# Splitting cross-attention queries with tokens on partitions, stacking them on TensorE, and cutting GpSimd's weight operations into pieces

### What is the reference?

```python
x = layernorm(x + self_attention(x))            # x: (16, 112, 256), its own norm inside
# cross-attention: 16 heads of 16 features, context (16, 375, 192)
q = (x @ xWq + bq).reshape(B, 112, 16, 16).transpose(0, 2, 1, 3)
k = (ctx @ xWk + bk) ...; v = (ctx @ xWv + bv) ...
attn = softmax(clip(q @ k.T * 0.25, -1e4, 1e4)) # uniform where anything is NaN
x = layernorm(x + (attn @ v) @ xWo + bo)
# feed-forward, FF = 704
quant = lambda a: nearest_fp4(a / scale) * scale # scale = max|a| over 16 values / 6
h = silu(quant(x) @ quant(w_gate).T) * (quant(x) @ quant(w_up).T)
x = layernorm(x + quant(h) @ quant(w_down).T)
```

### What was edited?

The queries are projected with tokens on partitions (the bias enters as a matmul of a row of ones with the bias row), into one PSUM bank for each sequence. ScalarE writes the high part and its copies, VectorE the middle and low parts, into `qslots`: for each token and head six slots of 16 features. TensorE turns the 96 columns of each head, and VectorE and ScalarE copy the turned rows into `qst`. The six query transfers are gone. The order of the slots is changed so that keys and queries agree. The second sequence's query turns stand between the first score matmuls; 12 and 2 warming matmuls ahead of and between the scores and twice 3 around the turns of x1 are removed, as their place is taken by other work. The load of scan pieces 3 to 9 stands behind both key stacks. GpSimd's operations on 128x1408 weights are issued as four of 128x352 each (`CUTS = 4`), and its part of the key split as two. On VectorE the weight-scale steps stand elsewhere: the wait for the first weight load is behind the moments of the self-attention norm, and the first weight grid of GpSimd waits for steps that come behind that norm. The self-attention outputs and x1 use a PSUM bank for each sequence.

```diff
...
-TERMS = [(0, 3), (1, 2), (2, 1)]
-ROWS = HD * sum(n for _, n in TERMS)
+KEY_PARTS, QUERY_PARTS = (0, 0, 1, 0, 2, 1), (0, 1, 0, 2, 0, 1)
+SLOTS = len(KEY_PARTS)
+ROWS = HD * SLOTS
...
-        qparts, qrest = sb("qparts", [128, 3, DK, T], BF16), hT
+        qslots = sb("qslots", [N, NB, H, SLOTS, HD], BF16)
+        qrest = hs
...
+        q_at = (bank[0][0:N, 0:D], bank[2][0:N, 0:D])
+
+        def turned_query_bank(b, half):
+            return bank[(1, 3)[half]] if b == 0 else bank[4 + half]
...
             for b in range(NB):
-                row = 0
-                for part, times in TERMS:
+                for part in range(3):
                     if part == 0:
                         sp.wait_ge(keys_hi, DK * (b + 1))
                     else:
-                        sp.wait_ge((keys_mid, keys_low)[part - 1], b + 1)
-                    for _ in range(times):
-                        sp.dma_start(kst[b][row:row + HD], kparts[b][:, part]).then_inc(keys_stacked[b], 16)
-                        row += HD
-            load_scan(3, 4)
-            row_of, row = {}, 0
-            for part, times in TERMS:
-                for other in range(times):
-                    row_of.setdefault(other, []).append(row)
-                    row += HD
-            for other, signal, count in ((0, q_hi, DK), (1, q_mid, 1), (2, q_low, 1)):
-                sp.wait_ge(signal, count)
-                for row in row_of[other]:
-                    sp.dma_start(qst_both[row:row + HD], qparts[:, other]).then_inc(queries_stacked, 16)
-            load_scan(5, 6, 7, 8, 9)
+                        sp.wait_ge((keys_mid, keys_low)[part - 1], (1, DK)[part - 1] * (b + 1))
+                    for slot in range(SLOTS):
+                        if KEY_PARTS[slot] == part:
+                            sp.dma_start(kst[b][slot * HD:(slot + 1) * HD], kparts[b][:, part]).then_inc(keys_stacked[b], 16)
+            load_scan(3, 4, 5, 6, 7, 8, 9)
...
-                last = mm(bank[0][0:N, b * D:(b + 1) * D], prT[:, b, :], vs[:, b, :])
-            last.then_inc(pv_ps, 1)
+                mm(bank[b][0:N, 0:D], prT[:, b, :], vs[:, b, :]).then_inc(pv_ps, 1)
             keys(0, 1)
-            keys(1, 0, 1)
-
-            pe.wait_ge(h_ok, NB)
-            for b in range(NB):
+            keys(1, 0)
+
+            for b in range(NB):
+                pe.wait_ge(h_ok, b + 1)
                 for k in range(DK):
                     last = turn(bank[1][:, k * T + b * N:k * T + (b + 1) * N], hs[:, b, k * 128:(k + 1) * 128], ident[0:N, 0:N])
             last.then_inc(hT_ps, 1)
...
             pe.wait_ge(hT_ok, DK)
             for b in range(NB):
                 for k in range(DK):
-                    last = mm(bank[2][0:N, b * D:(b + 1) * D], hT[:, k, seq_of(b)], wfc[:, k, :], start=k == 0, stop=k == DK - 1)
-            last.then_inc(fc_ps, 1)
-            values(0)
+                    last = mm(bank[2 + b][0:N, 0:D], hT[:, k, seq_of(b)], wfc[:, k, :], start=k == 0, stop=k == DK - 1)
+                last.then_inc(fc_ps, 1)
+            keys(1, 1)
+            pe.wait_ge(bo_sum, 1)
+            pe.wait_ge(bq_read, 16)
+            mm(q_at[0], ones[0:1, 0:N], bq_row[:], stop=False)
+            values(0, 0)
+
+            for b in range(NB):
+                pe.wait_ge(x1_ok, b + 1)
+                for k in range(DK):
+                    last = turn(bank[3 - 2 * b][:, k * N:(k + 1) * N], x1s[:, b, k * 128:(k + 1) * 128], ident[0:N, 0:N])
+                last.then_inc(x1T_ps, 1)
+            mm(q_at[1], ones[0:1, 0:N], bq_row[:], stop=False)
+
+            def queries(b):
+                pe.wait_ge(x1T_ok, b + 1)
+                pe.wait_ge(cross_in, 16)
+                for k in range(DK):
+                    last = mm(q_at[b], x1T[:, k, seq_of(b)], xwq[:, k, :], start=False, stop=k == DK - 1)
+                last.then_inc(q_ps, 1)
+
+            def turn_queries(b, half):
+
+                pe.wait_ge(q_high_copied, b + 1)
+                pe.wait_ge(q_low, b + 1)
+                if b == 1:
+                    pe.wait_ge(values_ok, 2)
+                at = turned_query_bank(b, half).bitcast(BF16)
+                for h in range(HH):
+                    last = turn(at[0:ROWS, h * N:(h + 1) * N], qslots[:, b, half * HH + h].rearrange("q s d -> q (s d)"), identb[0:N, 0:N])
+                last.then_inc(qT_ps, 1)
+
+            queries(0)
+            queries(1)
+            values(0, 1, 2)
             mean(0)
-            pe.wait_ge(bo_sum, 1)
-            keep_warm(3, bank[0])
-
-            pe.wait_ge(x1_ok, NB)
-            for b in range(NB):
-                for k in range(DK):
-                    last = turn(bank[3][:, k * T + b * N:k * T + (b + 1) * N], x1s[:, b, k * 128:(k + 1) * 128], ident[0:N, 0:N])
-            last.then_inc(x1T_ps, 1)
-            keep_warm(3, bank[0])
-            pe.wait_ge(x1T_ok, 1)
-            pe.wait_ge(cross_in, 16)
-            for m in range(DK):
-                for k in range(DK):
-                    last = mm(bank[2 * m][:, 0:T], xwq[:, k, m * 128:(m + 1) * 128], x1T[:, k, :], start=k == 0, stop=k == DK - 1)
-                last.then_inc(q_ps, 1)
-            values(1)
-            mean(1)
+            turn_queries(0, 0)
+            turn_queries(0, 1)
+            values(1, 0, 1)
...
+            pe.wait_ge(ones_ok, NB)
+            pe.wait_ge(keys_stacked[0], 16 * 6)
+            pe.wait_ge(queries_stacked[1], 1)
+            scores(0, 0)
+            pe.wait_ge(q_rest, NB)
+            pe.wait_ge(q_high_copied, NB)
+            scores(0, 1)
+            values(1, 2)
+            mean(1)
+            turn_queries(1, 0)
+            turn_queries(1, 1)
+            scores(0, 2)
             pe.wait_ge(values_ok, 2 * NB)
             pe.wait_ge(mean_ok, 1)
-            pe.wait_ge(ones_ok, NB)
-            keep_warm(12, bank[4])
-            pe.wait_ge(keys_stacked[0], 16 * 6)
-            pe.wait_ge(queries_stacked, 16 * 6)
-            scores(0, 0, 1)
-            keep_warm(2, bank[7])
-            scores(0, 2)
+            for half in range(2):
+                pe.wait_ge(queries_stacked[half], NB)
             turn_gate_up(0, 0)
...
-            keys_high(0)
+            keys_high(0, 0, 1)
             keys_middle(0)
+            keys_high(1, 0)
 
             act.wait_ge(hT_ps, 1)
             for k in range(DK):
                 nc.scalar.activation(hT[:, k, :], bank[1][:, k * T:(k + 1) * T], ACT.Identity, scale=gammaT[:, k:k + 1], bias=betaT[:, k:k + 1]).then_inc(hT_ok, 1)
-            keys_high(1)
+            keys_high(1, 1)
+            magnitude(0)
+            for b in range(NB):
+                act.wait_ge(x1T_ps, b + 1)
+                copy(x1T[:, :, b * N:(b + 1) * N], bank[3 - 2 * b][:, 0:DK * N].rearrange("p (k n) -> p k n", n=N)).then_inc(x1T_ok, 1)
+
+            def per_head(b):
+                return q_at[b].rearrange("q (h d) -> q h d", d=HD)
+
+            def queries_high(b):
+                act.wait_ge(q_ps, b + 1)
+                copy(qslots[:, b, :, 0, :], per_head(b)).then_inc(q_hi, 1)
+                act.wait_ge(q_hi, b + 1)
+                copy(qslots[:, b, :, 2:5:2, :], qslots[:, b, :, 0, :].unsqueeze(2).broadcast_to([N, H, 2, HD])).then_inc(q_high_copied, 1)
+
+            def queries_kept(b, half):
+                act.wait_ge(qT_ps, 2 * b + half + 1)
+                copy(qst_both[0:ROWS, half * HH:(half + 1) * HH, b, :], turned_query_bank(b, half).bitcast(BF16)[0:ROWS, 0:HH * N].rearrange("p (h q) -> p h q", h=HH)).then_inc(queries_stacked[half], 1)
+
+            queries_high(0)
+            queries_high(1)
             keys_middle(1)
-            act.wait_ge(x1T_ps, 1)
-            copy(x1T[:], bank[3][:, 0:DK * T].rearrange("p (k n) -> p k n", n=T)).then_inc(x1T_ok, 1)
-            magnitude(0)
-            for m in range(DK):
-                act.wait_ge(q_ps, m + 1)
-                nc.scalar.activation(qparts[:, 0, m], bank[2 * m][:, 0:T], ACT.Identity, bias=bqT[:, m:m + 1]).then_inc(q_hi, 1)
+            queries_kept(0, 1)
             values_out(0)
+            queries_kept(1, 1)
             values_out(1)
             act.wait_ge(mean_ps, NB)
-            nc.scalar.activation(vmeanT[:].rearrange("p b k -> p (b k)"), bank[1][:, 508:512], ACT.Identity, scale=1.0 / NK).then_inc(mean_ok, 1)
+            nc.scalar.activation(vmeanT[:].rearrange("p b k -> p (b k)"), bank[7][:, 508:512], ACT.Identity, scale=1.0 / NK).then_inc(mean_ok, 1)
             magnitude(1)
...
-            dve.wait_ge(keys_in, 48)
-            nc.vector.tensor_reduce(csum[:, 0, :], cT[0], X, ALU.add).then_inc(csum_ok, 1)
             dve.wait_ge(consts, 1)
             dve.wait_ge(s_ps, 1)
             nc.vector.scalar_tensor_tensor(out=sc[:], in0=bank[3][0:N, 0:T].rearrange("p (b n) -> p b n", b=NB), scalar=D ** -0.5,
                                            in1=causal[:].unsqueeze(1).broadcast_to([N, NB, N]), op0=ALU.mult, op1=ALU.add).then_inc(s_masked, 1)
```

(165 more changed lines are left out.)

### What did one profiled run look like?

The page is one execution under the profiler, slowest core; times in us unless marked ns, Lnnn a source line. Parts: engine busy times, 40 slices in busy tenths (PEclk is TensorE's granted clock), DMA queues, the critical chain, the costliest instruction groups (busy, mean ns, idle before and its releaser), DMA issues.

```text
span 136.2 us, 2167 instructions; the slowest of 8 cores (132.9 to 136.2 us)
## 1 busy us (share of the span) xinstructions
PE 108.0 (79%) x835; PEld 75.6 (55%) x835; DVE 102.9 (76%) x167; ACT 46.8 (34%) x125; POOL 50.3 (37%) x50
## 2 busy tenths in 40 slices
PE   5699894699999696039906979986998999999950
PEld 2197461478786263028605877875866555558530
DVE  5824899969869489988999975739397768899741
ACT  3010512430456014022522255775683222342300
POOL 7200069234190799957999000000002121222021
PEclk9999888758888888755875588888888888888887
DMA  4998999999998988000200634720200000000011
GB/s 124 239 235 232 237 373 318 304 177 257 241 248 174 215 252 292 8 0 33 106 0 0 166 110 93 256 95 23 114 0 5 0 0 0 0 0 2 0 34 34
DMA packets 7341, 17.02 MB, mean 125 GB/s; under 512 B 1072, under 2 KB 3728, under 8 KB 7332
## 3 DMA queue, kind: packets, MB, share of 16 engines
q1 hardware_dynamic: 7332, 16.89, 46.2%
HBM read 13.63 MB, written 0.24 MB: 102 GB/s over the span
## 4 chain that ended last, share of the span: by engine, by line
PE 39%; DVE 28%; DMA 19%; ACT 4%; SPq 3%; issue 3%; POOL 1%; POOLq 0%; DVEq 0%; ACTq 0%
PE ps L302 35%; DMA raw<-in_w_gate 8%; DMA floor_b<-floor_rows 5%; DVE mparts L1026 4%; DVE nmx L1022 4%; PE ps L305 4%; DMA qst<-qparts 4%; DVE nmx L1014 4%; DVE nmx L1005 3%; DVE hs L932 3%; ACT prob L782 2%; DMA floor_rows<-floorT 2%; DVE prob L1034 1%; DVE wsc L895 1%; DVE qparts L994 1%
## 5 line engine op out<-in xcount | busy, mean ns | idle before, releaser
L1005 DVE TENSOR_REDUCE nmx<-ps 112x2 f32<-112x750 f32 x16 | 14.5, 931 | 5.7 <-PE ps L302 5.6
L302 PE MATMUL ps<-warm 128*128 128x512 bf16 (+1 forms) x47 | 16.0, 465 | 1.8 <-DVE warm L942 1.4
L782 ACT ACTIVATE prob<-ps 125x448 f32<-125x448 f32 x24 | 12.9, 542 | 9.5 <-PE ps L302 9.3
L1034 DVE SCALAR_TENSOR_TENSOR prob<-prob,floor_b 125x1344 f32<-125x1344 f32 x8 | 12.3, 1552 | 3.8 <-DMA floor_b<-floor_rows 3.8
L1226 POOL TENSOR_SCALAR rstd<-mv 112x1 f32<-112x1 f32 x4 | 0.9, 225 | 35.1 <-DVE mv L926 35.1
L302 PE MATMUL ps<-kst,qst 96*112 96x375 bf16 x32 | 10.4, 423 | 1.6 <-DMA qst<-qparts 1.3
L302 PE MATMUL ps<-qst,kst 99*125 99x112 bf16 x96 | 10.8, 249 | 0.9 <-ACT prob L782 0.7
L302 PEld LDWEIGHTS ps<-qst,kst 99*125 99x125 bf16 x96 | 9.0, 161 | 2.3 <-ACT prob L782 1.7
L1241 POOL TENSOR_TENSOR raw<-wt,wsc 128x1408 f32<-128x1408 f32 x3 | 8.3, 2781 | 4.3 <-DVE wt L887 4.2
L305 PE MATMUL ps<-identb,mparts 112*24 112x112 bf16 x4 | 1.0, 249 | 11.2 <-DVE mparts L1026 11.2
L1248 POOL TENSOR_TENSOR wt<-raw,wsc 128x1408 f32<-128x1408 f32 x3 | 7.8, 2588 | 3.7 <-DVE wsc L903 3.6
(11 more groups left out here) (169 smaller groups left out, 252.9 us busy)
## 6 DMA issues: line engine op xcount, KB each, us to landing
scan<-in_scan SPq DMA_DIRECT2D x6, 484.0 KB, 10.9
kst<-kparts SPq DMA_DIRECT2D x12, 187.5 KB, 9.7
prob<-in_scan SPq DMA_DIRECT2D x4, 484.0 KB, 9.1
floor_b<-floor_rows SPq DMA_DIRECT2D x4, 437.5 KB
kparts<-in_scan SPq DMA_DIRECT2D x2, 484.0 KB, 10.0
raw<-in_w_gate SPq DMA_DIRECT2D x1, 704.0 KB, 11.4
raw<-in_w_up SPq DMA_DIRECT2D x1, 704.0 KB, 13.3
raw<-in_w_down SPq DMA_DIRECT2D x1, 704.0 KB, 14.4
```

The costliest lines, as they stand in the source:

```text
L302: return nc.tensor.matmul(o, l, r, start=start, stop=stop)
L782: nc.scalar.activation(prob[i][:, c, :], bank[4 + g % 2][0:KP, 0:G * N], ACT.Exp, scale=SCALE, accum_out=wsum[b][:, g:g + 1]).then_inc(exp ...
L1005: nc.vector.tensor_reduce(nmx[b][:, half, 1, first:first + 2], ps[0:N, at * 512:(at + 2) * 512].rearrange("p (j k) -> p j k", j=2)[:, :, 0 ...
L1034: nc.vector.scalar_tensor_tensor(out=prob[i][:], in0=prob[i][:], scalar=1.0, in1=fl, op0=ALU.min, op1=ALU.max).then_inc(clip_ok[i], 1)
```

### How fast was the old version?

| what | value |
|---|---|
| time, median of 3 runs | 139.54 us (139.26 to 139.68) |
| profiled execution, span of its slowest core | 136.2 us (cores 132.9 to 136.2) |
| PE busy / PE weight loads | 108.0 us (79%) / 75.6 us |
| DVE busy | 102.9 us (76%) |
| ACT busy | 46.8 us (34%) |
| POOL busy | 50.3 us (37%) in 50 instructions |
| DMA bytes | 17.02 MB |
| chain that ended last | PE 39%, DVE 28%, DMA 19% |

### What was expected?

Up to about 73 us a serial chain with idle gaps bounds the kernel, then nearly full TensorE and ScalarE. Savings of 3.5, 4.4 and 7.7 sum to 15.6 us, less 3 leaves 12.6: 126.9 us, range 121 to 133.

### Did it help?

Faster: a run takes 4.5% less time than it did.

The changed kernel takes 134.55 us (median of 4 runs, 132.96 to 142.53) beside 139.4 us (138.46 to 139.68) for the kernel before in the same session. The medians lie 4.9 us apart. The ratio is 0.9549, 95% interval 0.9496 to 0.9602: 4.5% or 6.3 us faster, half of the 12.6 us forecast. The measured time lies above the range of 121 to 133 us.

The account below looks back on a forecast made before the run.

Parts of the forecast that it names:

- The norm: Self-attention norm: two small VectorE operations taking 4.47 us, put ahead of GpSimd's weight work, should take about 1 us: 3.5 us less.
- The queries: From projection end to first scores, 8.9 us with 5.08 in the last transfer; new path 4.5 us: 4.4 us less.
- these 7.9 us: Gains ahead of the first scores, 3.5 us at the norm and 4.4 us at the queries, counted fully toward the end time.
- The maxima: VectorE's waits behind GpSimd leave TensorE idle 11.2 us in two times; quarters make each under 0.8 us: 7.7 us less.
- The 3 us taken off for keys and scan pieces that arrive late: Allowance of 3 us: second sequence's keys and scan pieces 3 to 9 issued later, DMA nearly full, TensorE taking them in order.
- The warning of a kernel of 142 us: Strongest way to slower: second key split late, stacking and scan pieces some 12 us late, added TensorE turns; slower 0.04.
- TensorE and ScalarE are nearly full from 73 us on: Behind about 73 us both engines are nearly full, so that part gives nothing back.

### Why was the prediction right in direction and wrong in size?

The direction was forecast; the size was not: 12.6 us were forecast, 6.3 us (4.5%) measured. The main cause of the gain is the cutting of GpSimd's weight operations, which, put into the kernel before without the rest, made it 3.2% faster (ratio 0.9675, 0.9516 to 0.9833). All the rest, with the operations whole, made it 1.4% faster (0.9863, 0.9737 to 0.999). Half of the forecast gain is missing first of all because the first maxima, the row maxima that VectorE takes from the scores, started at 50.80 us instead of 48.13 although the scores came 8.0 us earlier. Milestones on core 0 of each profiled execution, in us (a turn is TensorE's transpose of the parts of the maxima):

| | before | changed | changed, weight operations whole | changed, w_gate's work first, w_up's limit later |
|---|---|---|---|---|
| first scores (TensorE) | 47.52 | 39.50 | 41.76 | 39.56 |
| first maxima (VectorE) | 48.13 | 50.80 | 52.93 | 45.64 |
| turn of the 1st maxima (TensorE) | 59.96 | 60.10 | 64.67 | 53.71 |
| turn of the 2nd | 72.65 | 67.22 | 74.86 | 60.42 |
| turn of the 4th | 88.05 | 85.10 | 89.46 | 76.83 |

**The norm, forecast 3.5 us less when its two VectorE operations stand ahead of GpSimd's weight work: right.** From the end of its moments (19.47 and 19.54 us) to its end pass 5.6 us before and 2.7 us after, 3.0 us less, and the two operations take 0.65 instead of 4.47 us.

**The queries, forecast 4.4 us less without their transfers: right.** From the end of both projections (34.5 us in TensorE's timeline, 38.6 before) to the first scores pass 5.0 us instead of 8.9, 4.0 us less. The first scores came 8.0 us earlier, where the two terms summed to 7.9. That match is partly luck: together they measured 7.0 us, and 1.1 us more came from between them, where no term stood (from the norm's end at 25.10 and 22.20 us to the end of the projections).

**That these 7.9 us reach the end: wrong, and this is the step that failed.** I took the first scores as the mark and did not ask what VectorE, which must take the maxima, has ahead of them in its order. Before the change that work was done at 45.7 us, and VectorE idled until the scores came. (Each weight is quantized in steps: GpSimd scales it to its grid, ScalarE takes the magnitudes, the limit bounds them from below, an addition and a subtraction round, and GpSimd scales back.) After it, the first maxima stand behind the limit of w_up, which waits for ScalarE's magnitudes (to 48.1 us), which wait for GpSimd's grid of w_up. That grid started at 40.97 us instead of 36.99, since its scales had moved behind the split of the queries, and took 5.7 us instead of 2.6: the cut by itself brings four pieces to 3.0 us, and VectorE rounded w_gate during the rest. The limit itself took 2.76 us instead of 0.89, beside GpSimd's pieces. So TensorE stood 9.0 us, and the first maxima came 2.7 us later than before. Putting w_gate's work ahead of w_up's and the limit behind the first maxima's shifts, with nothing else changed, brought the turn of the first maxima from 60.10 to 53.71 us and the ratio from 0.955 to 0.936 (0.9262 to 0.945). That shows this cause, and its worth in the time: about 2.7 of the 6.3 us that were missing. With a wait of GpSimd on its own previous piece ahead of each piece as well, the ratio was 0.919 (0.908 to 0.9295), which is 11.3 us of the 12.6 us forecast; the two intervals overlap a little, so this last part is not shown.

**The maxima, forecast 7.7 us less with GpSimd's operations in quarters: right on core 0 of the changed kernel, wrong as a rule.** TensorE's wait for the parts of the maxima fell from 11.2 to 3.3 us there, and from the first maxima to the turn of the second ones pass 16.4 us instead of 24.5. But that each wait would be under 0.8 us does not hold. VectorE isn't always let in when the next piece ends: with the pieces alone in the kernel before, one operation on 112x8 elements took 6.41 us on core 0, through to the end of eight pieces, and six of eight cores had one of over 5 us. Core 3 of the changed kernel had one of 6.64 and one of 4.26 us. Since the slowest core is the time, a wait of that kind on any core counts. The Trainium skill, page "SBUF — State Buffer", section "Who interferes with whom", says that VectorE and GpSimd share a port pair and that, against a VectorE instruction in a two-port mode, whoever issues first holds it "for the whole instruction". The kernel before agrees: a small operation ended at 54.03 us with GpSimd's 3.16 us one, at 54.00. The same page's section "Summary: rules for kernel authors" says that the second one blocks until the first finishes. Here the measurement goes beyond that: it blocked until several later GpSimd instructions had finished too, and the measurement decides.

**The 3 us taken off for keys and scan pieces that arrive late: wrong in its reason.** TensorE's waits for DMA from 38 us on came to 0.7 us on core 0, and up to 90 us to at most 1.0 us on any core. An allowance was due, but for VectorE's order. The warning of a kernel of 142 us from the same source did not come true either.

**That TensorE and ScalarE are nearly full from 73 us on, and nothing comes back there: a wrong reading.** In the kernel before TensorE was busy for 54.9 of the 63.2 us behind 73 us, but ScalarE for only 26.6. And the times there moved: from the turn of the second maxima to that of the fourth pass 17.9 us instead of 15.4, and behind it 44.6 us instead of 48.2. In the stretch from the third to the fourth turn TensorE was busy for 9.26 instead of 7.36 us with nearly the same matmuls (122 and 125), at a granted clock of 0.67 instead of 0.81.

**What stays open.** On core 0, 3.0 us of the gain were there at the turn of the fourth maxima and 3.6 us came behind it. In that part core 0 was granted 0.97 of TensorE's full clock after the change and 0.81 before it. From the end of the last clip of the probabilities to the end, 1.7 us were gained (34.15 to 32.48 us, at 0.81 and 0.96), and nearly all of that goes with the clock: core 2 of the kernel before took 32.59 us there at 0.99. Of the other 1.9 us, up to the end of that clip (14.0 to 12.1 us, at 0.81 and 1.00), the split between the change and the clock isn't settled. Which of the two engines wins the port at the end of a piece, and why cores of one run differ, was not found out.

### What carries over to other kernels?

When a producer is made faster, read its consumer's program ahead of the first instruction that uses it, and follow each wait there back to its source: the milestone to forecast is the consumer's start, 50.80 us here, not the producer's, 39.50. Reordering that work was worth about 2% on top of the change. Cutting a long GpSimd operation into pieces shortens VectorE's waits only where VectorE is let in between them, so look at the longest wait on every core, not at the mean on one; a wait of GpSimd on its own previous piece let VectorE in on every core here.

### What did the runs show of the hardware?

- A row of GpSimd instructions that none of their waits holds up can pass VectorE over at each end: 6.41 us through the ends of eight pieces, and 6.98 us for a clip (125x1344) of 1.55 us. In the four profiled kernels with pieces and without breaks, 11 of 32 cores had a 112x8 operation or a clip of over 3 us. With a wait of GpSimd on its own previous piece ahead of each piece, none of 16 cores had one: no 112x8 operation took more than 0.95 us and no clip more than 2.3 us, in both kernels tried.
- It goes both ways: a GpSimd piece of 0.78 us took 2.16 us behind a VectorE operation with two SBUF inputs. With the breaks, GpSimd's last weight piece ended at 90.2 us on core 0 instead of 80.0.
- VectorE's maxima from PSUM (112x750) took 0.92 to 0.94 us whether GpSimd worked or not. The Trainium skill, page "SBUF — State Buffer", section "Who interferes with whom", says that `tensor_reduce` never contends on trn2; the trace agrees.
- GpSimd's limit of 128x1408 took 3.78 us with one operation in the instruction (3.77 or 3.78 us on each of the eight cores), 1.36 us with two (a minimum with 3e38 ahead of the maximum), and 2.16 us in four pieces with two.
